# Edges loaded first, dense steps dealt anew, and mean squares by transposes and ScalarE accumulation

### What does this kernel compute?

```python
def _L0_gnn_ref(...):                       # two relational layers
    h = node_feat @ W_emb + b_emb
    norm = _edge_norm(etype, dst, h.dtype)
    for l in range(L):                      # L = 2
        W = jnp.einsum('rb,bdf->rdf', w_coe[l], bases[l])
        T = jnp.einsum('nd,rdf->rnf', h, W)
        msg = T[etype, src] * norm
        agg = jax.ops.segment_sum(msg, dst, num_segments=N)
        h = agg + h @ self_loop[l]
        h = bn_gamma[l] * (h - bn_mean[l]) * jax.lax.rsqrt(bn_var[l] + BN_EPS) + bn_beta[l]
        h = jax.nn.relu(h)
    return h
...
x = _layernorm(x + _L0_gnn_ref(x, ..., src, dst, edge_type_8), axis=-1)
x = _layernorm(x + _L1_gnn_ref(x, ..., edge_type_8), axis=-1)   # _rgcn (mean by type), then _gat (attention)
```

### What was edited?

Four things change.

1. ScalarE's queue waits for the edge loads before it issues the weight loads. The zeroing of XD moves from DVE to POOL.
2. DVE computes only layer 0's edge coefficients before the edge stream starts; layer 1's are computed in the first four steps of layer 0, from a byte copy of the type masks, and stored later.
3. The dense steps are dealt anew. Steps by stretch, before and after: layer 0 43 and 53 (three per edge step through s = 11, then one), between layers 0 and 1 8 and 13, layer 1 37 and 14, between layers 1 and 2 2 and 2, layer 2 14 and 22, scores 33 and 33. The conversion of the relation weights goes from s = 2 to s = 5 of layer 0.
4. The first layer norm of the dense stream needs the mean square of each node of pT (features on partitions). Before: ScalarE squares pT (384 columns), and PE multiplies each squared tile by a column of 1/D. After: PE transposes pT into bank 4, which the x transposes also use, and ScalarE squares each transposed tile with a sum along the row (`accum_out`).

```diff
+            g_.memset(XD[:, 0:LATE * D], 0.0)
+            g_.memset(XD[:, LATE_END * D:T * D], 0.0).then_inc(places_zeroed, 1)
...
-                    if l == 0 and s == 2:
+                    if l == 0 and s == 5:
...
-        DENSE = {0: lambda s: 2 if s < HALF - 1 else 1, "relations": 1, "between": (0, 8, 2), 1: lambda s: 1 + int(s % 3 == 0), 2: lambda s: int(s % 2 != 0)}
+        DENSE = {0: lambda s: 3 if s < 12 else 1, "relations": 0, "between": (0, 13, 2), 1: lambda s: int(s % 2 == 0), 2: lambda s: int(s % 6 != 0)}
...
         def _(act):
+            act.wait_ge(edges_loaded, 8 * 16)
             for dst_ap, src_ap in LOAD_LIST:
...
                     for t in range(n):
-                        nc.tensor.matmul(BK[7][:, t * (D + 1):(t + 1) * (D + 1)], pT[q % 3][:, t * D:(t + 1) * D], KC[:, :],
-                                         start=True, stop=True)
-                    pe.wait_ge(p_squared, q + 1)
-                    for t in range(n):
-                        o = SUB * (D + 1) + t
-                        last = nc.tensor.matmul(BK[7][:, o:o + 1], p2[q % 2][:, t * D:(t + 1) * D], KC[:, D:D + 1],
+                        last = nc.tensor.matmul(BK[7][:, t * (D + 1):(t + 1) * (D + 1)], pT[q % 3][:, t * D:(t + 1) * D], KC[:, :],
                                                 start=True, stop=True)
                     last.then_inc(q_made, 1)
                 if (a := sub(k, 2)):
...
+                    if q >= 4:
+                        pe.wait_ge(p_squared, q - 3)
                     for t in range(n):
                         last = nc.tensor.transpose(BK[4][:, t * D:(t + 1) * D], XB[q % XRING][:, t * D:(t + 1) * D], ident[:, :])
...
+                if (a := sub(k, -1)):
+                    q, y, n = a
+                    pe.wait_ge(p_ready, q + 1)
+                    pe.wait_ge(xT_copied, min(q + 4, NSUB + 1))
+                    if q >= 1:
+                        pe.wait_ge(p_squared, q)
+                    for t in range(n):
+                        last = nc.tensor.transpose(BK[4][:, t * D:(t + 1) * D], pT[q % 3][:, t * D:(t + 1) * D], ident[:, :])
+                    last.then_inc(p_turned, 1)
...
-                if (a := sub(k, -1)):
-                    q, y, n = a
-                    act.wait_ge(p_ready, q + 1)
-                    nc.scalar.activation(p2[q % 2][:, 0:n * D], pT[q % 3][:, 0:n * D], ACT.Square).then_inc(p_squared, 1)
...
+                if (a := sub(k, -1)):
+
+                    q, y, n = a
+                    act.wait_ge(p_turned, q + 1)
+                    if q >= 2:
+                        act.wait_ge(y_variance, q - 1)
+                    for t in range(n):
+                        last = nc.scalar.activation(p2[q % 2][:, t * D:(t + 1) * D], BK[4][:, t * D:(t + 1) * D], ACT.Square, scale=D ** -0.5,
+                                                    accum_out=ms[q % 2][:, t:t + 1])
+                    last.then_inc(p_squared, 1)
...
-            nc.vector.memset(XD[:, 0:LATE * D], 0.0)
-            nc.vector.memset(XD[:, LATE_END * D:T * D], 0.0).then_inc(places_zeroed, 1)
...
-                    nc.vector.tensor_tensor(var1[q % 2][:, 0:n], BK[7][:, SUB * (D + 1):SUB * (D + 1) + n], m2[q % 2][:, 0:n],
-                                            ALU.subtract).then_inc(y_variance, 1)
+                    v.wait_ge(p_squared, q + 1)
+                    nc.vector.tensor_tensor(var1[q % 2][:, 0:n], ms[q % 2][:, 0:n], m2[q % 2][:, 0:n], ALU.subtract).then_inc(y_variance, 1)
...
+                    if l == 0 and 0 <= s < 4:
+                        edge_coefficients(TM, OHU, wcb1[:, :], 2 * s)
+                        edge_coefficients(TM, OHU, wcb1[:, :], 2 * s + 1)
+                        if s == 3:
+                            nc.vector.tensor_tensor(cut(TM, P), cut(TM, P), bc_mid(nrm_late, B), ALU.mult).then_inc(coefs1_ready, 1)
```

More of the change, by code:

```diff
@@ L105, in gnn_program @@
         hT, p2, z2 = ([sb(f"{n}{k}", [P, SW]) for k in range(2)] for n in ("hT", "p2_", "z2_"))
-        m2, var1, sd1, rs1, zv, sd2, rs2 = ([sb(f"{n}_{k}", [P, SUB]) for k in range(2)]
-                                            for n in ("m2", "var1", "sd1", "rs1", "zv", "sd2", "rs2"))
+        m2, var1, sd1, rs1, zv, sd2, rs2, ms = ([sb(f"{n}_{k}", [P, SUB]) for k in range(2)]
+                                                for n in ("m2", "var1", "sd1", "rs1", "zv", "sd2", "rs2", "ms"))
         ident = sb("ident", [P, P])
@@ L135, in gnn_program @@
         b1c = sb("b1c", [P, 1])
+        wcb1 = sb("wcb1", [T, R * B])
         ATT = sb("ATT", [P, 1024])
@@ L167, in gnn_program @@
         BT = BT_cols[0:PART * NB, :]
-        SR_f, CT_f, CB_f = places(G[:, 4 * HALF * D:], P, [IP * D, PART * R, PART * NB])
+        SR_f, CT_f, CB_f, OHU_f, nrmL_f = places(G[:, 4 * HALF * D:], P, [IP * D, PART * R, PART * NB, R * P // 4, P])
+        OHU, nrm_late = OHU_f[0:T, :].bitcast(u8), nrmL_f[0:T, :]
         SR, CT, CB = SR_f[0:PART * R, :], CT_f[0:PART * NB, :], CB_f[0:PART * R, :]
@@ L193, in gnn_program @@
         places_zeroed, count_ends, counts_carried = (sem(n) for n in ("places_zeroed", "count_ends", "counts_carried"))
-        coefs_ready, coefs_stored = sem("coefs_ready"), sem("coefs_stored")
+        coefs_ready, coefs_stored, coefs1_ready, coefs1_stored = (sem(n) for n in ("coefs_ready", "coefs_stored", "coefs1_ready", "coefs1_stored"))
         weight_products, act_weights, dve_weights = (sem(n) for n in ("weight_products", "act_weights", "dve_weights"))
@@ L205, in gnn_program @@
         x_transposed, xT_copied, h1_made, hT_ready, h2_made = (sem(n) for n in ("x_transposed", "xT_copied", "h1_made", "hT_ready", "h2_made"))
-        p_ready, p_squared, q_made, z_ready, z_squared, out_ready = (sem(n) for n in ("p_ready", "p_squared", "q_made", "z_ready", "z_squared", "out_ready"))
+        p_ready, p_turned, p_squared, q_made, z_ready, z_squared, out_ready = (sem(n) for n in ("p_ready", "p_turned", "p_squared", "q_made", "z_ready", "z_squared", "out_ready"))
         y_mean2, y_variance, y_deviation, y_scale = (sem(n) for n in ("y_mean2", "y_variance", "y_deviation", "y_scale"))
@@ L361, in _ @@
             sp.dma_start(ty_d.rearrange("o (t e) -> (o t) e", e=P), TU).then_inc(coefs_stored, 16)
+            sp.wait_ge(coefs_ready, 1)
+            sp.dma_start(cb_d[0].rearrange("b (t e) -> t b e", e=P), cut(WS, P)).then_inc(coefs_stored, 16)
+            sp.dma_start(ci_d.rearrange("o (t e) -> (o t) e", e=P), inv).then_inc(coefs_stored, 16)
             sp.wait_ge(parts_taken, 9)
@@ L367, in _ @@
                              ).then_inc(parts_moved, 16)
[L368 to L371, removed]
             sp.wait_ge(dve_weights, 5)
@@ L378, in _ @@
             sp.wait_ge(dense_weights, 7)
-            sp.wait_ge(coefs_stored, 64)
+            sp.wait_ge(coefs_stored, 48)
             def load_coefficients(l, g):
@@ L401, in next_coefficients @@
                             sp.wait_ge(products_made, n - 2)
+                        if g == NG[0]:
+                            sp.wait_ge(coefs1_stored, 16)
                         load_coefficients(*((l, g) if g < NG[l] else (l + 1, g - NG[l])))
@@ L454, in _ @@
             for kind, l, s, steps in ITEMS:
+                if kind == "relations":
+                    sp.wait_ge(coefs1_ready, 1)
+                    sp.dma_start(cb_d[1].rearrange("b (t e) -> t b e", e=P), cut(TM, P)).then_inc(coefs1_stored, 16)
                 if kind == "step":
@@ L884, in _ @@
             act.wait_ge(dense_weights, 7)
-            act.wait_ge(coefs_stored, 64)
+            act.wait_ge(coefs_stored, 48)
             def transposed(l, g):
@@ L947, in _ @@
                 if kind == "relations":
+                    act.wait_ge(coefs1_stored, 16)
                     act.wait_ge(weight_products, 4)
@@ L1029, in _ @@
                 nc.vector.tensor_scalar(OH[:, r * P:(r + 1) * P], ef[:, 2 * P:3 * P], float(r), None, ALU.is_equal)
+                nc.vector.tensor_scalar(OHU[:, r * P:(r + 1) * P], ef[:, 2 * P:3 * P], float(r), None, ALU.is_equal)
             v.wait_ge(edge_columns, 1)
@@ L1065, in _, with edge_coefficients @@
             v.wait_ge(weights_loaded, LOADS * 16)
-            for r in range(R):
[L1067 to L1075, removed]
+            nc.vector.tensor_copy(nrm_late, nrm)
+            nc.vector.tensor_copy(wcb1[:, :], wcb[0:T, R * B:2 * R * B])
+            def edge_coefficients(a, types, weights, r):
+                for b in range(B):
+                    o, w = a[:, b * P:(b + 1) * P], weights[:, r * B + b:r * B + b + 1]
+                    if r == 0:
+                        last = nc.vector.tensor_scalar(o, types[:, 0:P], w, None, ALU.mult)
+                    else:
+                        last = nc.vector.scalar_tensor_tensor(out=o, in0=types[:, r * P:(r + 1) * P], scalar=w, in1=o,
+                                                              op0=ALU.mult, op1=ALU.add)
+                link(last)
```

(3 more changed lines are left out.)

### What did one profiled run look like?

How to read it: one execution, slowest core, us unless ns; L and a number is a source line. 1 busy time by engine, 2 the same in 40 slices (tenths; PEclk the granted TensorE clock), 3 DMA queues, 4 the chain that set the end, 5 groups by cost and what they waited for, 6 DMA issues and landing times. The chain is left out here.

```text
span 1516.9 us, 20385 instructions
## 1 busy us (share of the span) xinstructions
PE 1208.3 (80%) x5864; PEld 785.9 (52%) x5864; DVE 977.6 (64%) x2579; ACT 726.8 (48%) x2002; POOL 862.7 (57%) x803
## 2 busy tenths in 40 slices
PE   0449989539888999999999799999999878629860
PEld 0035555315554566666656556565655666518650
DVE  2964554305445479999999666656665579879860
ACT  0116655406444577777788623333332559713331
POOL 0777777777777777777500477700000377705775
PEclk9979999859999999999999899999999879859995
DMA  4345687516775546787875322212221224202321
GB/s 110 97 140 144 206 165 174 132 40 193 221 212 179 154 146 203 210 209 228 225 211 159 103 73 67 75 54 62 58 62 50 75 79 120 86 27 85 99 69 35
DMA packets 188204, 191.06 MB, mean 126 GB/s; under 512 B 27165, under 2 KB 149159, under 8 KB 187854
## 3 DMA queue, kind: packets, MB, share of 16 engines
q1 hardware_dynamic: 159398, 165.59, 38.1%
q0 software_dynamic: 25184, 21.18, 5.6%
q10 hardware_dynamic: 3512, 2.99, 0.9%
HBM read 141.98 MB, written 65.39 MB: 137 GB/s over the span
## 5 line engine op out<-in xcount | busy, mean ns | idle before, releaser
L504 POOL DMA_INDIRECT G<-l_d,slot_i x98 | 100.1, 1021 | 237.2 <-issue 237.2
L698 PE MATMUL BK<-CBM,V 128*128 128x512 f32 (+1 forms) x400 | 183.4, 602 | 0.0
L504 POOL DMA_INDIRECT G<-y_d,slot_i x98 | 105.7, 1079 | 134.1 <-issue 134.1
L1180 DVE TENSOR_TENSOR CBM<-CBM,EW 128x2048 f32<-128x2048 f32 (+1 forms) x50 | 112.4, 2249 | 101.5 <-ACT EW L890 88.5
L690 PE MATMUL BK<-CBM,V 128*128 128x512 f32 (+1 forms) x400 | 172.6, 584 | 0.0
L832 ACT ACTIVATE m<-BK 128x3 f32<-128x3 f32 x131 | 22.2, 169 | 309.6 <-PE BK L627 309.5
L622 PEld LDWEIGHTS BK<-KC,pT 128*128 128x128 f32 x782 | 107.0, 198 | 103.1 <-issue 101.6
L1139 DVE TENSOR_TENSOR var<-BK,m 128x3 f32<-128x3 f32 x131 | 20.7, 158 | 206.6 <-ACT m L832 206.4
L622 PE MATMUL BK<-KC,pT 128*128 128x129 f32 x782 | 117.7, 288 | 39.7 <-DVE Z L1157 38.5
L564 POOL DMA_INDIRECT out<-CBM,lead_i x98 | 98.9, 1010 | 82.8 <-ACT CBM L992 53.2
L1199 DVE SCALAR_TENSOR_TENSOR CBM<-TYP,EW 128x512 f32<-128x512 uint8 (+1 forms) x200 | 122.7, 676 | 21.4 <-PE BK L690 20.5
(11 more groups left out here) (300 smaller groups left out, 2671.4 us busy)
## 6 DMA issues: line engine op xcount, KB each, us to landing
CBM<-cb_d SPq DMA_DIRECT2D x48, 1024.0 KB
XB<-in_x SPq DMA_DIRECT2D x130, 192.0 KB
out<-Z SPq DMA_DIRECT2D x130, 192.0 KB
xs_d<-G SPq DMA_DIRECT2D x24, 256.0 KB, 7.6
hT_d<-EW SPq DMA_DIRECT2D x24, 256.0 KB, 2.8
h_d<-EW SPq DMA_DIRECT2D x24, 256.0 KB
EW<-hT_d SPq DMA_DIRECT2D x24, 256.0 KB, 3.5
EW<-xs_d SPq DMA_DIRECT2D x24, 256.0 KB, 7.4
```

What stands on the lines that cost most here:

```text
L504: g_.indirect_dma_start(out=to[:, t, :], out_offset=None, in_=table, in_offset=bass.IndirectOffsetOnAxis(ap=idx[:, t:t + 1], axis=0), boun ...
L698: last = nc.tensor.matmul(u, V[l][:, b * D:(b + 1) * D], cb[:, b, :], start=False, stop=(b == B - 1))
L1180: nc.vector.tensor_tensor(cb, cb, bc_mid(XT[n % 2][:, 0:c], B), ALU.mult).then_inc(coefs_applied, 1)
```

### How long did it take before?

| what | value |
| --- | --- |
| time, median of 3 runs | 1518.49 us (1510.98 to 1520.58) |
| the profiled execution: its own time, its span | 1518.63 us, 1516.9 us |
| busy share: PE, DVE, ACT, POOL | 80%, 64%, 48%, 57% |
| PE busy in 300 to 400 us (layer 0, second half) | 64.49 of 100 us |
| PE, DVE, ACT busy in 600 to 700 us (layer 1) | 95.64, 92.68, 78.01 of 100 us |
| PE, DVE, ACT busy in 1000 to 1100 us (layer 2) | 98.39, 62.51, 32.40 of 100 us |
| POOL busy in 400 to 500 us, 70 indirect DMAs | 78.94 of 100 us |
| first layer-0 transposes on PE | 101.05 us |
| one dense step in a row of two on PE: start of its first product to the next one's | 125.38 to 128.84 us |

### Faster or slower?

The kernel needs nearly the same time, 0.33% less.

The kernel after takes 1512.98 us (median of 12 runs, 1505.18 to 1519.0) against 1518.26 us for the kernel before (12 runs, 1510.98 to 1520.96). The ratio is 0.9967, with a 95% interval of 0.9952 to 0.9983: 5 us faster (0.0033 x 1518.26), where 44 us were forecast. The profiled execution took 1509.16 us.

The account below looks back on a forecast made before the run. GpSimd was taken to bound layer 0, TensorE layers 1 and 2, GpSimd and short serial chains the rest. Terms -18 - 48 + 26 - 5 = -45 us gave 1474 us, range 1438 to 1515 us.

Parts of the forecast that it names:

- Edges first moves layer 0's end by 18 us: Layer 0: with edges loaded alone, all its gathers and layer 1's first move with the edges, -18 us.
- GpSimd never pauses before that gather: Up to layer 1's first gather at 531.8 us GpSimd never pauses, so layer 0's end follows from its first gather.
- ten more dense steps fill TensorE's idle third of 300 to 400 us: Layer 0: TensorE must follow the earlier gathers; it idles about a third of 300 to 400 us, filled by ten dense steps.
- Layer 1 shorter by 48 us: Layer 1: removing 23 dense steps of 3.46 us would take off 80 us; GpSimd's indirect DMAs limit this to -48 us.
- GpSimd's 11.4 us per group: Layer 1: GpSimd needs eight indirect DMAs of 1.43 us, 11.4 us, for each of the first 13 groups.
- Layer 2 longer by 26 us less 5 us: Layer 2: eight more dense steps add 26 us; mean squares by transposes instead of products save 5 us there.
- Nothing changes behind layer 2, from 1194.7 us on: Behind 1194.7 us GpSimd and short serial chains rule, and nothing there changes.
- The way to a slower kernel, dense steps of 6 us in a row because bank 4 is shared: x transposes wait for ScalarE's squares: 6 us instead of 3.46, 39 early in layer 0 add 100 us; 1540 us total.
- Edges landing about 20 us earlier: Kernel start: edges, landing at 33.45 us before the change, land about 20 us earlier when loaded alone.

### Why was the prediction right and wrong?

The forecast was 1474 us, 44 us faster; the kernel became 5 us faster, 1512.98 against 1518.26 us at the median. The direction was right, and the time lay just inside the range (its upper end was 1515 us), but the forecast gain was more than eight times the measured one. The step that failed is the new deal of the dense steps, which the forecast counted as 48 us off layer 1 for 26 us more in layer 2, with no cost elsewhere. Measured as a whole, it gained nothing. Against the same kernel with the old deal, layer 1 became 26.4 us shorter with the old mean squares and 28.0 us with the new, layer 2 29.3 and 24.2 us longer, and layer 1 began 14.1 and 2.6 us later. The early edge loads alone made the kernel 11.5 us faster (ratio 0.9924); with the new deal added this was lost (1.0003), with the new squares added about half of it was (0.9961), and the two together ended at 0.9967.

The main cause is that the last steps taken out of layer 1 saved little there and cost their full price where they went. With just the eight steps that had gone to layer 2 dealt back, the kernel took 1495.41 us (ratio 0.9869): layer 2, where TensorE had been busy for 346 of 360 us, became 23.1 us shorter, and layer 1 only 9.0 us longer, since TensorE had been waiting there for a load.

- **Edges first moves layer 0's end by 18 us: nearly right for that part, lost in the sum.** With the edges first and nothing else, the first gather moved from 39.76 to 23.64 us and layer 1's first gather from 531.8 to 515.0 us; the profile's span ended 16.0 us earlier, the measured gain was 11.5 us. With all three parts layer 1's first gather came at 520.8 us, 11.0 us earlier. The forecast's premise was that GpSimd never pauses before that gather; it did, for 3.8 us before the change and 5.1 us after, until the last rows of layer 0 were stored, so TensorE's work set the end as well. And the forecast had ten more dense steps fill TensorE's idle third of 300 to 400 us. In 300 to 350 us TensorE was busy for 19.59 of 50 us, and the early gathers alone brought that to 33.81 us, so the same hole was counted twice. With the old squares the new deal made GpSimd wait 15.0 us there and delayed layer 1's first gather by 14.1 us.
- **Layer 1 shorter by 48 us: wrong, 21.1 us.** Two things were left out. First, the sum has no term for the five extra dense steps between the layers, which would have cost nothing only if TensorE had been waiting for GpSimd there. TensorE lagged: before the change the last layer-0 gather started at 459.6 us and the last layer-0 transposes at 498 us. So thirteen steps of 4.16 us stood on TensorE's path, and layer 1's first product came at 574.5 us instead of 559.3, though its gathers came 11 us earlier. Second, GpSimd's 11.4 us per group was taken as the layer's only other limit. With the late start TensorE was behind the gathers, and the steps without a dense step, 7.9 us long, waited for a load of hT_d that SyncE issues behind a store that waits for ScalarE: 23.4 us of such waits against 1.0 us before. With that load moved ahead of the store and the deal untouched the kernel took 1498.88 us (ratio 0.9891), and this wait fell to 1.7 us. With the five steps put back from between the layers into layer 1 it fell to 1.9 us as well, but waits for the gathers, 15.4 us, took its place, and no gain could be told (ratio 0.9956).
- **Layer 2 longer by 26 us less 5 us: right in mechanism and nearly in size, 17.0 us.** With the old squares the eight extra steps cost 29.3 us, 3.7 us each (eight of the forecast's 3.46 us are 28 us, not 26); the new squares gave 10.7 us back on 22 steps, twice what was counted. These two are read from one execution at the slow end of its runs.
- **Nothing changes behind layer 2, from 1194.7 us on: wrong by 5 us.** The rest took 326.7 to 327.8 us in every kernel with the new squares and 322.2 to 322.7 us in every kernel with the old ones. ScalarE is busier there (155.80 instead of 141.00 us). Of the 5.6 us, 3.2 us are GpSimd's one wait for ScalarE's finished rows (56.4 instead of 53.2 us) and 2.1 us lie between the first and the last gather of the scores (130.8 instead of 128.7 us); that ScalarE's extra work causes both was not tested.
- **The way to a slower kernel, dense steps of 6 us in a row because bank 4 is shared: the mechanism was there, the price was too high.** TensorE does wait for ScalarE's squares, 77.1 us in all, and dense steps in a row take 4.16 us instead of 3.53, not 6. Lone steps became cheaper: a layer-0 step with one dense step went from 13.1 to 12.5 us. On balance the new squares cost 5.6 us with the old deal and win about as much with the new one, where more steps stand alone in layer 2.
- **Edges landing about 20 us earlier: nearly right, 15.0 us.** The traces show the edges read at 33.45 us when weight loads from ScalarE's queue ran beside them, and at 18.44 us when these waited (15.83 to 17.04 us in the six variants). The Trainium skill, "DMA: Bandwidth & Descriptors", section "Issuing engines are not separate DMA queues", says that DMAs from different engines run on the same 16 DMA engines and interleave. This trace agrees.

### What carries over to other kernels?

Work that fills gaps has a price by place, and the price changes as it is taken away. Here fifteen steps moved out of a crowded stretch were worth 14 us, and the next eight cost 15 us: where they left, the next limit showed, a load queued behind a store in SyncE's order, and where they went there was no room. Before work is dealt anew, read for each stretch what the path engine's idle time waits for, at the place it comes from as well as where it goes, and count a hole in the timeline once only. When several changes come together, time each alone: here one of three was worth more than all together.

### What did the runs show that was not expected?

- A ScalarE activation with a sum along the row shows as two instructions: the activation, 267 ns for 128 columns, and an ACTIVATION_READ_ACCUMULATOR of 201 ns. Three of each replaced one square of 515 ns over 384 columns.
- TensorE's granted clock in layer 1 was 0.99 before the change and 0.95 after, where the engine waited for loads, so part of the stretch ran at the lower level of 1.2 GHz. It was 0.97 with the load ahead of the store, 0.98 with the eight steps back, and 0.95 with the five steps back, where the engine waited for gathers instead. What this cost in time was not measured apart.
